# A decoder layer on one core: group-norm sums with moving squares, gate in column tiles, down weights split first

**Profile.** How to read it: one execution, slowest core, us unless ns; L and a number is a source line. 1 busy time by engine, 2 the same in 40 slices (tenths; PEclk the granted TensorE clock), 3 DMA queues, 4 the chain that set the end, 5 groups by cost and what they waited for, 6 DMA issues and landing times. The chain is left out here.

```text
span 960.2 us, 18373 instructions
## 1 busy us (share of the span) xinstructions
PE 856.5 (89%) x5878; PEld 729.9 (76%) x5879; DVE 637.9 (66%) x1454; ACT 397.1 (41%) x805; POOL 473.4 (49%) x443
## 2 busy tenths in 40 slices
PE   6899999999999889999998699999999999999700
PEld 4787788778887668888887498888888888888600
DVE  6767765676567556777777667676776667666426
ACT  4333233222332412233322046666666665666504
POOL 0242333233433322555555357777776777775344
PEclk9899999999999999999999899999999999999955
DMA  9541112111210035322222849999999999997665
GB/s 331 189 167 45 45 45 87 44 44 44 86 45 33 23 109 167 105 101 99 94 93 99 288 127 287 265 274 280 268 271 268 280 275 261 287 236 164 164 168 215
DMA packets 72461, 155.39 MB, mean 162 GB/s; under 512 B 9872, under 2 KB 10304, under 8 KB 72032
## 3 DMA queue, kind: packets, MB, share of 16 engines
q1 hardware_dynamic: 49840, 99.40, 31.5%
q0 software_dynamic: 22576, 55.42, 23.8%
HBM read 110.27 MB, written 44.52 MB: 161 GB/s over the span
## 5 line engine op out<-in xcount | busy, mean ns | idle before, releaser
L1884 POOL DMA_INDIRECT y_rows<-arena,place_token x96 | 154.9, 1614 | 91.1 <-issue 72.0
L1873 POOL DMA_INDIRECT xg<-x_rows,place_token x96 | 103.5, 1078 | 43.0 <-issue 26.8
L940 PE MATMUL ps<-arena,raw 128*128 128x192 f32 x576 | 100.9, 333 | 1.2 <-DVE arena L1662 0.9
L940 PEld LDWEIGHTS ps<-arena,raw 128*128 128x128 f32 x576 | 95.9, 194 | 4.9 <-issue 4.2
L589 PE MATMUL ps<-w_hi,x_hi 128*128 128x512 f32 (+1 forms) x332 | 79.2, 361 | 4.6 <-DVE x_lo L1396 3.8
L940 PE MATMUL ps<-arena,mid_flat 128*128 128x192 f32 x432 | 74.7, 330 | 2.3 <-DVE arena L1662 2.3
L940 PEld LDWEIGHTS ps<-arena,mid_flat 128*128 128x128 f32 x432 | 69.9, 190 | 8.8 <-DVE arena L1662 8.5
L589 PE MATMUL ps<-w_lo,x_hi 128*128 128x512 f32 (+1 forms) x332 | 74.3, 346 | 0.0
L589 PE MATMUL ps<-w_hi,x_lo 128*128 128x512 f32 (+1 forms) x332 | 74.2, 346 | 0.0
L1745 POOL TENSOR_TENSOR arena<-arena,attn_pack 128x512 f32<-128x512 f32 x12 | 16.8, 1403 | 116.0 <-DVE arena L1287 116.0
L1146 ACT ACTIVATE arena<-ps,arena 96x512 f32<-96x512 f32 x48 | 32.8, 683 | 97.7 <-PE ps L953 94.8
(11 more groups left out here) (231 smaller groups left out, 1971.7 us busy)
## 6 DMA issues: line engine op xcount, KB each, us to landing
raw<-in_gu SPq DMA_DIRECT2D x24, 768.0 KB
mid_flat<-in_gu SPq DMA_DIRECT2D x18, 768.0 KB
raw<-in_dn SPq DMA_DIRECT2D x24, 256.0 KB
y_rows<-zero SPq DMA_DIRECT2D x20, 256.0 KB
mid_flat<-in_dn SPq DMA_DIRECT2D x18, 256.0 KB
arena<-in_gu SPq DMA_DIRECT2D x6, 768.0 KB
arena<-in_xT SPq DMA_DIRECT2D x16, 256.0 KB
x_res<-in_x SPq DMA_DIRECT2D x16, 256.0 KB, 2.7
```

The lines of the kernel that those rows point to most:

```text
L940: m = pe.matmul(out, wgu[slot][:, q, part * P:(part + 1) * P], xgT[:, p, q, :], start=(q == 0), stop=(q == KC - 1))
L1873: pool.indirect_dma_start(out=xg[:, place, h, :], out_offset=None, in_=x2_d, in_offset=bass.IndirectOffsetOnAxis(ap=place_token[:, 2 * n + ...
L1884: pool.indirect_dma_start(out=y2_d if p and n < DUAL else y_d, out_offset=bass.IndirectOffsetOnAxis(ap=place_token[:, 2 * n + h:2 * n + h ...
```

**Timings so far.**

- median of 3 runs: 951.74 us (949.85 to 955.11)
- profiled execution, its own time: 962.05 us
- span of its trace: 960.2 us
- mean granted TensorE clock: 0.961
- PE busy (share of the span): 856.5 us (89%)
- DVE busy: 637.9 us (66%)
- POOL busy: 473.4 us (49%)
- ACT busy: 397.1 us (41%)

**Reference program.**

```python
q, k = rotate(silu(x @ Wq)), rotate(silu(x @ Wk)); v = x @ Wv      # 16 heads of 32
o = chunked_linear_attention(q, k, v)                              # chunks of 128, state per head
x_g = o * sigmoid(x @ Wg1 @ Wg2)                                   # Wg1: 512 x 32, Wg2: 32 x 512
ms = mean(x_g ** 2 over each head's 32)                            # the group norm's sums
x = layernorm(x + (x_g * rsqrt(ms + eps) * weight) @ Wo)
e = expert_ids(token)                                              # 4 experts
x = layernorm(x + (silu(x @ ctx[e].T) * (x @ ctx[e].T)) @ ctx[e].T)
for n in range(48):                                                # top 8 of 48, at most 192 tokens each
    y[tok_n] += w_n * ((silu(xb_n @ Wg_n) * (xb_n @ Wu_n)) @ Wd_n)
out = layernorm(x + y)
```

**Change tried.** The group norm's sums: before, the squares were the stationary operand and a column of ones per head moved (4 columns), so the sums came out with tokens on the partitions. Now the `heads` mask (32 columns) is stationary and the squares move, 128 columns, into four column tiles; ScalarE copies the sums and TensorE turns them. The four products stand ahead of the third pass of the v projection. In the gate, the 512-long sum of the first product is no longer accumulated: each 128-row part goes to a column tile of its own, and the second product, with `wg2` four times below itself and in fp32, adds them up; the fp32r parts of g1 and wg2 are gone. The output projection starts on `o_hi`, waits for `o_lo` only ahead of its third pass, and the state's cut stands ahead of `o_lo` on VectorE. In the experts, the down weights are split first on ScalarE and VectorE, and the scaling of y stands behind the split of h. The scatters' wait on the other parity begins one expert later. Left out below: semaphores' names, the loads of `wg2`, and the router's bank.

```diff
@@ -64,7 +64,7 @@
 ATTN_PACK = [("eye", P, (P,)), ("cos", P, (CH, HD)), ("sin", P, (CH, HD)), ("dk", P, (H,)), ("lam", P, (G,)), ("nw", P, (KC,)),
-             ("dq", P, (G, P)), ("block", P, (P,)), ("wg1", P, (KC, 3 * RANK))]
+             ("dq", P, (G, P)), ("block", P, (P,)), ("wg1", P, (KC, RANK)), ("heads", P, (HD,))]
 SORT_PACK = [("before", P, (P,)), ("ids", P, (NT,)), ("tile_no", P, (SLOT_T,)), ("n_iota", P, (E2,)),
@@ -102,6 +102,7 @@
         "block": (by_row[:, None] == by_row[None, :]),
+        "heads": (by_row[:, None] == np.arange(HD)[None, :]),
         "before": (i[:, None] < i[None, :]),
@@ -203,14 +204,15 @@
         weighted = take("weighted", [P, H, P])
-        wg2 = take("wg2", [3 * RANK, D]); wg2_parts = sb("wg2_parts", [3 * RANK, D], F32R)
-        g1_parts = sb("g1_parts", [3 * RANK, P], F32R)
+        wg2 = sb("wg2", [KC * RANK, D])
+        g1 = take("g1", [KC * RANK, P])
         tanh_gate = take("tanh_gate", [P, G, P])
...
         squares = take("squares", [P, G, P])
+        ms_rows = take("ms_rows", [P, P])
         ms_eps = take("ms_eps", [P, H]); rms_inv = take("rms_inv", [P, H])
@@ -591,12 +593,12 @@
 
-            def project(n, made, read, times, b, c):
+            def project(n, made, read, times, b, c, between=None):
 
...
                 at_least(pe, read, times)
-                three_passes(ps[:, PX, :], x_hi, x_lo, w_hi[:, n], w_lo[:, n]).then_inc(made, 1)
+                three_passes(ps[:, PX, :], x_hi, x_lo, w_hi[:, n], w_lo[:, n], between=between).then_inc(made, 1)
 
@@ -604,8 +606,8 @@
 
-            def project_v(b, c):
-                project(2, v_made, k_silu, 4 * b + c, b, c)
+            def project_v(b, c, between=None):
+                project(2, v_made, k_silu, 4 * b + c, b, c, between)
 
@@ -614,7 +616,7 @@
                 for k in range(KC):
-                    m = pe.matmul(ps[0:3 * RANK, PM, 0:P], wg1[:, k, :], xT[:, c % 2, k, :], start=(k == 0), stop=(k == KC - 1))
+                    m = pe.matmul(ps[k * RANK:(k + 1) * RANK, PM, 0:P], wg1[:, k, :], xT[:, c % 2, k, :], start=True, stop=True, skip_group_check=True)
                 m.then_inc(g1_made, 1)
@@ -623,8 +625,14 @@
                 for g in range(G):
-                    m = pe.matmul(ps[:, PS, g * HG:(g + 1) * HG], squares[:, g, :], block_diag[:, 0:P:HD], start=True, stop=True)
+                    m = pe.matmul(ps[g * HD:(g + 1) * HD, PS, 0:P], heads, squares[:, g, :], start=True, stop=True, skip_group_check=True)
                 m.then_inc(ms_made, 1)
+
+            def turn_sums(b, c):
+
+                t = 4 * b + c
+                pe.wait_ge(ms_copied, t + 1)
+                pe.transpose(ps[:, PS + 1, 0:P], ms_rows[:, :], eye[:, :]).then_inc(ms_turned, 1)
 
@@ -637,12 +645,12 @@
                 t = 4 * b + c
-                pe.wait_ge(oT_copied, t + 1)
+                pe.wait_ge(o_high, t + 1)
                 at_least(pe, w_split, W_PARTS)
...
                 at_least(pe, r1_made, t)
-                three_passes(ps[:, PM, :], o_hi, o_lo, w_hi[:, 3], w_lo[:, 3], between=between).then_inc(wo_made, 1)
+                three_passes(ps[:, PM, :], o_hi, o_lo, w_hi[:, 3], w_lo[:, 3], (oT_copied, t + 1), between).then_inc(wo_made, 1)
 
@@ -654,8 +662,8 @@
                 for k in range(KC):
-                    pe.matmul(ps[:, PS + 1, k * E2:(k + 1) * E2], gatew[:, k * P:(k + 1) * P], pick[:, :], start=True, stop=True)
-                pe.matmul(ps[:, PS + 1, KC * E2:(KC + 1) * E2], ones[:, :], pick[:, :], start=True, stop=True).then_inc(sort_p, 1)
+                    pe.matmul(ps[:, PS + 3, k * E2:(k + 1) * E2], gatew[:, k * P:(k + 1) * P], pick[:, :], start=True, stop=True)
+                pe.matmul(ps[:, PS + 3, KC * E2:(KC + 1) * E2], ones[:, :], pick[:, :], start=True, stop=True).then_inc(sort_p, 1)
 
@@ -673,9 +681,9 @@
             def gate_high(t):
-                pe.wait_ge(g1_low, t + 1)
+                pe.wait_ge(g1_copied, t + 1)
                 for g in range(G):
-                    m = pe.matmul(ps[:, PM, g * P:(g + 1) * P], wg2_parts[:, g * P:(g + 1) * P], g1_parts[:, :], start=True, stop=True)
+                    m = pe.matmul(ps[:, PM, g * P:(g + 1) * P], wg2[:, g * P:(g + 1) * P], g1[:, :], start=True, stop=True)
                 m.then_inc(gate_made, 1)
@@ -702,16 +710,20 @@
                 turn_q(t)
-                project_v(bn, cn)
+                def sums_in_between(i):
+                    if i == 2 * KC - 1:
+                        sum_squares(*last_of(b, c))
+
+                project_v(bn, cn, None if first else sums_in_between)
                 if not first:
-                    sum_squares(*last_of(b, c))
+                    turn_sums(*last_of(b, c))
                 if isinstance(t, int) and t == 1:
...
                 if first:
-                    pe.wait_ge(wg2_split, 1)
+                    pe.wait_ge(late_in, 16 * (KC + 2))
                 gate_high(t)
@@ -776,6 +788,7 @@
             gate_low(b, c)
+            turn_sums(b, c - 1)
             turn_k(t)
@@ -790,6 +803,7 @@
             sum_squares(b, c)
+            turn_sums(b, c)
             project_o(b, c - 1, t, 3 * NB)
@@ -989,7 +1003,13 @@
                 act.wait_ge(g1_made, t + 1)
-                act.activation(g1_parts[:, :], ps[0:3 * RANK, PM, 0:P], ACT.Copy).then_inc(g1_copied, 1)
+                act.activation(g1[:, :], ps[:, PM, 0:P], ACT.Copy).then_inc(g1_copied, 1)
+
+            def copy_sums(b, c):
+                t = 4 * b + c
+                act.wait_ge(ms_made, t + 1)
+                at_least(act, ms_turned, t)
+                act.activation(ms_rows[:, :], ps[:, PS, 0:P], ACT.Copy).then_inc(ms_copied, 1)
 
@@ -1014,6 +1034,8 @@
                 copy_q(t)
+                if not first:
+                    copy_sums(*last_of(b, c))
                 copy_v(bn, cn)
@@ -1147,24 +1169,23 @@
                 first, last = is_first(n), left == 0
+                act.wait_ge(*weights_of(slot, turn))
+                at_least(act, dn_made[p], k)
+                act.activation(wdn_hi[p][:, 0, :], wdn[slot], ACT.Copy)
+                act.activation(wdn_hi[p][0:P // 2, 1, :], wdn_rest[slot], ACT.Copy)
+                act.activation(wdn_hi[p][P // 2:P, 1, :], wdn_rest[slot], ACT.Copy).then_inc(dn_high, 1)
                 act.wait_ge(gu_made[p], k + 1)
...
                     copy_x(1 - p, k + p)
-                if not first:
-                    scale_y(1 - p, k - (1 - p))
-
-                act.wait_ge(*weights_of(slot, turn))
-                at_least(act, dn_made[p], k)
-                act.activation(wdn_hi[p][:, 0, :], wdn[slot], ACT.Copy)
-                act.activation(wdn_hi[p][0:P // 2, 1, :], wdn_rest[slot], ACT.Copy)
-                act.activation(wdn_hi[p][P // 2:P, 1, :], wdn_rest[slot], ACT.Copy).then_inc(dn_high, 1)
                 act.wait_ge(h_made, 2 * (2 * k + p + 1))
...
                 act.activation(hc_hi[P // 2:P, p, :], h_c[P // 2:P, p, :], ACT.Copy).then_inc(h_high, 1)
+                if not first:
+                    scale_y(1 - p, k - (1 - p))
 
@@ -1288,15 +1309,10 @@
                 t = 4 * b + c
-                dve.wait_ge(ms_made, t + 1)
+                dve.wait_ge(ms_turned, t + 1)
                 at_least(dve, rms_made, t)
-                dve.tensor_scalar(ms_eps[:, :], ps[:, PS, 0:H], 1.0 / HD, 4 * RMS_EPS, ALU.mult, ALU.add).then_inc(ms_plus, 1)
-
-            def low_g1(b, c):
-                t = 4 * b + c
-                dve.wait_ge(g1_copied, t + 1)
-                part = slice(2 * RANK, 3 * RANK)
-                dve.tensor_tensor(g1_parts[part, :], ps[part, PM, 0:P], g1_parts[part, :].bitcast(F32), ALU.subtract).then_inc(g1_low, 1)
+                dve.tensor_scalar(ms_eps[:, :].rearrange("p (g j) -> p g j", g=G),
+                                  ps[:, PS + 1, 0:P].rearrange("p (g i) -> p g i", g=G)[:, :, 0:HG], 1.0 / HD, 4 * RMS_EPS, ALU.mult, ALU.add).then_inc(ms_plus, 1)
 
@@ -1355,7 +1371,6 @@
                     plus_eps(*last_of(b, c))
-                low_g1(b, c)
                 if first:
@@ -1363,14 +1378,15 @@
                 mask(t)
-                if not first:
-                    low_o(*last_of(b, c))
                 if c < CH - 1:
...
                                       block_diag[:, :].unsqueeze(1).to_broadcast([P, G, P]), ALU.mult).then_inc(add_cut, 1)
+                if not first:
+                    low_o(*last_of(b, c))
+                if c < CH - 1:
                     dve.wait_ge(add_cut, n + 1)
@@ -1675,6 +1687,10 @@
                 first, last = is_first(n), left == 0
+                dve.wait_ge(dn_high, 2 * k + p + 1)
+                dve.tensor_tensor(wdn_lo[p][:, 0, :], wdn[slot], wdn_hi[p][:, 0, :].bitcast(F32), ALU.subtract)
+                dve.tensor_tensor(wdn_lo[p][LO, 1, :], wdn_rest[slot], wdn_hi[p][rest_rows[slot], 1, :].bitcast(F32), ALU.subtract)\
+                   .then_inc(dn_split[p], 1)
                 dve.wait_ge(g_made, 2 * (2 * k + p) + 1)
```

(34 more changed lines are left out.)

**Predicted.** It took VectorE's loop, with its wait for GpSimd's power, to pace attention and TensorE to bound the experts. Terms 2 + 7 + 3 = 12 us, so 951.7 - 12 = 940 us, range 932 to 948.

**Effect.** The kernel now needs 1.6% less time.

The kernel after the change takes 937.14 us (median of 4, 935.25 to 939.50), beside 952.37 us (median of 4) for the kernel before on the same chip: 15.2 us less; the ratio of the two is 0.9841, 95% interval [0.9805, 0.9877]. The forecast was 940 us, and the chance of 0.80 stood on faster.

A forecast was written before the change was run, and what follows sets the result against it.

The forecast's parts named there:

- In the expert stage TensorE is the bound, and it stops for VectorE's copy: Expert stage: TensorE sets the pace but waits for the gathered rows, 2.3 us idle matmul and 8.8 us idle weight loads.
- About 7 us: Expert stage: the gain from VectorE's copy of the gathered rows no longer standing behind the down weights' splits.
- Splitting the down weights first is what helps: Expert stage: splitting during the up product takes these splits off the path from silu to down product; about 7 us.
- About 3 us of the last expert's 4.5 us come back: Expert stage's end: the last down product waited 4.5 us for its split; about 3 us return, serialized scatters take the rest.
- TensorE's stream isn't the loop that paces attention: Attention stage: VectorE's loop with GpSimd's power paces it, so freed TensorE time, some 0.5 us a tile, mostly becomes idle.
- The output projection's order, "2 us": Attention stage: starting on o_hi and cutting the state first removes project_o's wait; four tiles give 2 us.
- only where VectorE itself waits: Attention stage: the output projection's order gains only where VectorE waits for own_values, 0.50 us in tiles without a state update.
- The way to a slower time: Late sums add 0.4 us to 15 attention tiles, later scaling of y delays scatters: about 957 us; slower had chance 0.05.

**Why the prediction was right, and which sizes were off.**

**The main cause.** The 15.2 us came nearly all from the expert stage, and there from the queues' order alone: with only the expert stage's part of the change the kernel took 940.83 us beside 956.29 (ratio 0.9856 [0.9819, 0.9893], 13.8 us less by the ratio and 15.5 by the medians), and the experts' period fell from 7.31 to 7.02 us. Before, ScalarE and VectorE stood at the scaling of y, the expert's finished output, until the down product was done, with the splits for the next down product (its weights and its input h, each cut into a high and a low part) queued behind it. In half of the experts the split of h then came 0.2 to 0.5 us after TensorE could have used it. VectorE's placement work and the copy of the turned rows, which the next up product reads, were pushed behind it, and the up product waited for that copy. Over 46 experts the late down products cost 6.9 us and the late up products 7.0. It is not the standing still that costs: ScalarE had 65.0 us of idle there in 34 experts before and still 62.0 us in 35 with only the down weights' splits moved ahead, and that kernel already had 12.2 of the stage's 13.8 us.

**"In the expert stage TensorE is the bound, and it stops for VectorE's copy": right, and half of it.** The waits for the copy and for the split of h are gone in the trace after but for one late copy, and TensorE's pace is the same in nearly every expert without placement matmuls (0.61 us from turn to down product, 2.35 to 2.37 us to the next up product).

**"About 7 us" from it: the step that was mis-sized; the stage alone measured 13.8 us.** The size was taken from the idle time ahead of one group of up products (2.3 us of matmul, 8.8 us of weight loads). For the up products it came out: they gained 7.0 us, 4.9 as the time from the down product to the next up product and 2.1 as up products themselves, since one with a late copy takes 4.00 us for 3.90 while all its matmuls count as busy. What had no term was the down product's wait for the split of h in half of the experts, 6.9 us; the forecast priced it for the last expert alone. Only 2.0 us of it show as idle ahead of down products' matmuls between 551 and 894 us of the trace before. The rate tells it better: eight experts took 58.7 us before and 56.1 us after. The Trainium skill says in "Perfetto Trace Analysis", section "Identifying the Most-Contended Engine", that matmul busy time is a poor measure of TensorE's headroom and the busy share of its weight loads a good one. This case agrees. Two stretches of 120 us each, before (PE busy, PEld busy, DVE, ACT, POOL, clock, DMA share, GB/s):

```profile
600.00:720.00 120.00, 118.51 (x727) 103.12 (x726) 82.50 (x167) 75.25 (x163) 88.07 (x66) 1.00 1.00 272
720.00:840.00 120.00, 118.51 (x723) 103.19 (x722) 81.58 (x164) 75.51 (x163) 86.68 (x66) 1.00 1.00 274
```

and after:

```profile
600.00:720.00 120.00, 119.80 (x753) 107.50 (x752) 86.85 (x172) 78.08 (x170) 87.86 (x68) 1.00 1.03 281
720.00:840.00 120.00, 120.00 (x768) 108.06 (x767) 85.55 (x174) 78.92 (x172) 90.95 (x71) 1.00 1.02 279
```

Matmul busy time rose by 1.2% (237.02 to 239.80 us), weight loads' by 4.5% (206.31 to 215.57), and the experts' period fell by 3.9%. The DMA share reads 1.00 before, so the transfers were a rival for the bound; but after the change of order they moved more, 281 and 279 GB/s for 272 and 274, so they didn't hold the pace before.

**Splitting the down weights first is what helps: right, but not alone in it.** With that move only, the 47 periods took 331.5 us; with only the scaling of y put behind the splits they took 329.9; with both 329.9; before 343.7. Either takes the splits off the wait for the down product, and the second adds almost nothing to the period. The whole times were 942.77 us, 944.75 us and, with both, 940.83 us: with only the scaling put last, 3.6 us were lost again at the end, where the last scatters started 27.4 us after the last copy and not 23.8.

**"About 3 us of the last expert's 4.5 us come back": wrong, 0.4 us.** From the last copy of turned rows to the end the span had 65.5 us before and 65.1 with the expert part alone, and kernels with the expert stage of before have 64.0 to 66.1, so 0.4 us is within chance. The end is set by the serialized adding scatters: each pair waits until the last one has landed. GpSimd's timeline at the end of before:

```profile
912.05 1.41 POOL L1884 DMA_INDIRECT y_rows<-arena,place_token  x1 [3.77 <-issue]
...
918.69 1.41 POOL L1884 DMA_INDIRECT y_rows<-arena,place_token  x1 [3.50 <-DMA y_rows<-arena,place_token]
```

and, with the expert part alone, GpSimd and the last down product:

```profile
882.65 1.14 PE L953 MATMUL ps<-down_parts,x_hi 128*96 128x512 f32 x2 [2.72 <-DVE arena L1673]
...
889.07 1.41 POOL L1882 DMA_INDIRECT y_rows<-arena,place_token  x1 [3.53 <-issue]
...
895.77 1.41 POOL L1882 DMA_INDIRECT y_rows<-arena,place_token  x1 [3.56 <-issue]
```

The pairs are 6.6 us apart before and 6.7 with the expert part alone, 3.5 us of it waiting for the landing. The down product's wait of 4.5 us in the trace before cost nothing, as it ended on a chain that was later anyway; faster splits only turned it into a wait of 2.72 us for the scaling, which waits for the scatter.

**"TensorE's stream isn't the loop that paces attention": right in the main.** With only the sums and the gate changed the kernel stayed at 0.9984 [0.9967, 1.0002] of before and four tiles took 76.9 us for 76.8, though the sums' matmuls were busy half as long. The q projection waited 4.3 us for the copy of v over 13 tiles, for which the forecast had argued. The forecast knew that the gate's second product, now fp32, gets longer (by 0.30 us), but not that the turn of r stands right behind it and is on the loop: the stretch from the sums' scaling to the norm product grew from 5.18 to 5.48 us in one of the four tiles and by 0.5 us over the four, which ate the 0.3 us gained elsewhere. The first two things in this change's title gave nothing that stands clear of noise here.

**The output projection's order, "2 us": 4 us in the trace.** With that order alone the attention stage was 4.1 us shorter (278.2 to 274.1; 278.2 is the lowest of four traces with the old code, the highest is 280.8) and the kernel 6.4 us by the ratio (0.9933 [0.9917, 0.9950]). The tile without a state update gained 0.64 us, where 0.50 was argued. The step that failed was "only where VectorE itself waits": the other tiles gained 0.13 to 0.27 us, where the cut now stands one instruction away from the sum that reads it, which saves VectorE 0.20 us; that this is all of their gain is argued, not shown by itself. Beside the sums and the gate 3.3 us of it were left (274.9).

**The way to a slower time** (sums' copy and transpose late, scatters late) didn't come. VectorE has no idle time ahead of the sums' scaling in any tile of the trace after but the first and the last, and with only the sums and the gate changed the scaling came 0.1 to 0.2 us earlier after the norm product before it in three of four tiles. The scaling of y did come later, behind the split of h, but in the middle of the stage GpSimd has room for a later scatter: 179 us busy of 240.

In sum the terms were 2, 7 and 3 us, and are 3.3, 13.8 and 0.4 by stages in the traces, each give or take a microsecond or two by what same code differs between traces; the time moved by 15.2 us. That 12 came so near to 15.2 is in part luck, as two terms too small stood beside one too large. The scatters' changed wait (`n > DUAL`) wasn't tried by itself, but the kernels with only one of the two moves keep the old wait and have 12.2 and 13.8 us of the stage's 13.8, so it isn't what shortens the period.

**What to carry to other kernels.**

- In an in-order queue, put the instruction that waits for the far end of the pipeline (here the scaling of a finished product) last, and the work that the next step of the bound engine wants ahead of it. Then look at the stage's end too: with only the scaling moved, 3.6 us were lost there. Look for the long idle time ahead of one instruction and read what is queued behind it.
- Size a bound engine's stops by its rate (period, weight loads' busy time), not by its matmul busy time or by the idle of one group. A wait that ends on a later chain, as of the last expert, gives nothing back.
- Before speeding up TensorE in a stage where it is 97% busy, see whether another engine's queue has the same length. Here, with matmuls busy for 242.88 of 250 us in attention, a rewrite of two products gave nothing clear of noise, and moving one VectorE instruction by one place gave 0.2 us a tile.

**What the runs showed of the hardware.**

- Two VectorE instructions of 128 x 512 where the second reads the first's result start 0.80 us apart (148.02 and 148.82 in the trace with the expert part alone); with another between them each starts 0.60 us behind the last (150.65, 151.25 and 151.85 with the output projection's order alone).
- Sums with 4 moving columns: the four products, eight matmuls in the trace, took 0.80 us to the next product's start (157.09 to 157.89 in the trace with the expert part alone). With the 128 x 128 squares moving into four column tiles of 32, the eight took 0.36 us (214.05 to 214.41, after). The Trainium skill has this swap in "TensorEngine Tiling (Array Packing)", section "When to Use Tiling"; the trace agrees that it is faster, by 2.2 times here.
- A pair of indirect adding scatters of 96 rows takes 3.1 us on GpSimd (912.05 to 915.18 in the trace before), and the next pair, which waits for its landing, starts 3.5 us later: 6.6 to 6.7 us a pair.
